# Two bias rows of a mixer sweep: from float32 products of depth one to bfloat16 products of depth three

**Profiler page.** One profiled execution on the slowest core, in us unless ns is written; L12 is line 12 of the kernel. 1 busy time (PEld: TensorE's weight loads), 2 busy tenths in 40 slices (PEclk: granted clock), 3 DMA queues, 4 the chain that ended last, 5 costly groups with the idle time before them and its releaser, 6 DMA issues.

```text
span 2588.8 us, 37451 instructions
## 1 busy us (share of the span) xinstructions
PE 2130.3 (82%) x10197; PEld 1612.4 (62%) x10198; DVE 1368.6 (53%) x3284; ACT 1042.2 (40%) x1622; POOL 1391.3 (54%) x1356
## 2 busy tenths in 40 slices
PE   0001886899999996599989999899999999999998
PEld 0000554566666664477777777787777777777777
DVE  9997774223233233355555555455555555555555
ACT  5433654242332422144343434343534444443446
POOL 4994777710002005665757575757575756666550
PEclk9999998899999997799999999999999999999999
DMA  3001342122122203333333332333333323333360
GB/s 106 0 0 34 109 125 77 31 85 64 66 97 81 81 25 92 94 95 90 104 86 102 92 103 84 102 90 102 86 103 91 102 85 96 94 86 102 93 68 11
DMA packets 138294, 209.41 MB, mean 81 GB/s; under 512 B 47548, under 2 KB 101168, under 8 KB 138032
## 3 DMA queue, kind: packets, MB, share of 16 engines
q0 software_dynamic: 55840, 133.15, 19.5%
q10 hardware_dynamic: 57228, 66.83, 8.0%
q1 hardware_dynamic: 25092, 7.73, 1.3%
HBM read 177.88 MB, written 29.21 MB: 80 GB/s over the span
## 4 chain that ended last, share of the span: by engine, by line
PE 55%; DVE 15%; issue 10%; ACT 8%; POOL 7%; DMA 3%; DVEq 1%; ACTq 1%; POOLq 0%; SPq 0%
PE ps L892 14%; POOL ring L362 7%; PE ps L847 7%; PE ps L839 7%; PE ps L922 4%; PE ps L924 3%; PE ps L923 3%; ACT h_h L667 3%; DMA ring<-xn_rows,gather_idx 2%; PE ps L948 2%; PE ps L821 2%; PE ps L949 2%; PE ps L950 2%; DVE wts L1142 2%; ACT whole L666 2%
## 5 line engine op out<-in xcount | busy, mean ns | idle before, releaser
L362 POOL DMA_INDIRECT ring<-xn_rows,gather_idx x1008 | 1000.0, 992 | 979.0 <-PE ps L892 408.1
L666 ACT ACTIVATE whole<-ps,bn_t,bn_s 128x512 f32<-128x512 f32 (+1 forms) x416 | 319.9, 769 | 810.5 <-PE ps L924 690.6
L892 PE MATMUL ps<-ring,select 128*128 x2000 | 505.6, 404 | 115.2 <-SPq L421 60.9
L892 PEld LDWEIGHTS ps<-ring,select 128*128 128x128 f32 x2000 | 372.2, 197 | 230.2 <-issue 177.2
L1328 DVE TENSOR_SCALAR select<-iota,row_of,recs 128x128 f32<-128x128 f32 x1000 | 300.3, 358 | 246.9 <-PE ps L892 172.7
L1374 DVE TENSOR_TENSOR h_l<-whole,h_h 128x512 fp32r<-128x512 f32 (+1 forms) x416 | 272.1, 672 | 203.2 <-ACT h_h L667 202.5
L667 ACT ACTIVATE h_h<-ps,bn_t,bn_s 128x512 fp32r<-128x512 f32 (+1 forms) x416 | 317.3, 763 | 0.0
L345 POOL DMA_INDIRECT edge_table<-units,adr x233 | 225.2, 967 | 102.9 <-issue 77.0
L1367 DVE SCALAR_TENSOR_TENSOR x<-ps,rt,x 128x256 f32<-128x256 f32 x392 | 163.2, 477 | 161.0 <-PE ps L950 161.0
L948 PE MATMUL ps<-ew_h,h_h 128*128 128x256 f32 x784 | 231.5, 295 | 4.6 <-DVE x L1367 4.6
L949 PE MATMUL ps<-ew_l,h_h 128*128 128x256 f32 x784 | 220.6, 281 | 0.0
(11 more groups left out here) (217 smaller groups left out, 3063.2 us busy)
## 6 DMA issues: line engine op xcount, KB each, us to landing
ring<-xn_rows,gather_idx POOLq DMA_INDIRECT x1008
xa<-in_x ACTq DMA_DIRECT2D x26, 512.0 KB, 3.6
xn_rows<-xa_n ACTq DMA_DIRECT2D x13, 512.0 KB, 3.0
xmid<-xmT ACTq DMA_DIRECT2D x13, 512.0 KB, 3.0
xmT<-xmid ACTq DMA_DIRECT2D x13, 512.0 KB, 5.9
xa_n<-xn_rows ACTq DMA_DIRECT2D x13, 512.0 KB, 6.4
cx<-xm_rows ACTq DMA_DIRECT2D x13, 512.0 KB, 4.8
xm_rows<-xa ACTq DMA_DIRECT2D x12, 512.0 KB, 3.4
```

The lines of the kernel that those rows point to most:

```text
L362: pool.indirect_dma_start(ring[:, j, :], None, xn_rows, bass.IndirectOffsetOnAxis(ap=gather_idx[:, half, j % HALF:j % HALF + 1], axis=0),) ...
L666: nc.scalar.activation(whole[:, half, 0:w], src_, func, **k)
L892: mm(ps[:, 6, 0:D], select[:, t, :], ring[:, bass.ds((q % (RING // GT)) * GT + t, 1), :], start=False, stop=False).then_inc(tiles_used, 1)
```

**Timings so far.**

- Time, median of 3 runs: 2594.06 us (2592.14 to 2597.83)
- Profiled execution: 2590.68 us, span 2588.8 us
- Granted TensorE clock, mean: 0.972
- TensorE busy: 2130.3 us, 82%
- VectorE busy: 1368.6 us, 53%
- ScalarE busy: 1042.2 us, 40%
- GpSimd busy: 1391.3 us, 54%

**Computes.**

```python
xn = _layernorm(x, axis=-1)
x = x + segment_sum(edge_weight[:, None] * xn[src], dst, 6250) + mixer(xn)
x = x + experts(_layernorm(x))

def mixer(fx):                                        # 8 heads of 32, HID = 1024
    x_mid = layernorm(fx, ln1_w, ln1_b) @ Wx.T + bx   # split into heads
    q, k, v = softmax(x_mid @ Wq.T, -1), softmax(x_mid @ Wk.T, -2), x_mid @ Wv.T
    h = (q @ (k.T @ v)) @ Wo.T + bo + fx
    y = layernorm(h, ln2_w, ln2_b)
    return gelu(y @ W1.T + b1) @ W2.T + b2 + h
```

**Modification.** Both biases are loaded into three partitions each. VectorE splits them once, ahead of the first sweep, into a bfloat16 part, the bfloat16 part of the rest, and the rest, and by columns of the identity puts part q into partition q. Each float32 product of depth one becomes a bfloat16 product of depth three, three rows of ones by the three parts. TensorE waits once for the split, ahead of the second sweep. There are four more small loads at the start.

```diff
-        bo_row = sb("bo_row", [1, D])
-        b2_row = sb("b2_row", [1, D])
...
+            bias_in, bias_of = mb("bias_in", [BIAS_PARTS, 2, D]), mb("bias_of", [BIAS_PARTS, 2, D])
+            bias_part = [mb(f"bias_part{q}", [BIAS_PARTS, 2, D], BF16) for q in range(BIAS_PARTS)]
+            bias_rows = mb("bias_rows", [BIAS_PARTS, 2, D], BF16)
+            bias_ones = mb("bias_ones", [BIAS_PARTS, P], BF16)
...
-                     (bx_s[:, :], bx), (b1_s[:, :], b1), (bo_row[0:1, :], bo), (b2_row[0:1, :], b2),
+                     (bx_s[:, :], bx), (b1_s[:, :], b1), *((bias_in[q:q + 1, r, :], a) for q in range(BIAS_PARTS) for r, a in enumerate((bo, b2))),
...
-                    ins = mm(tile(0, j), ones[0:1, :], bo_row[0:1, :], start=False, stop=True)
+                    ins = mm(tile(0, j), bias_ones[:, :], bias_rows[:, 0, :], start=False, stop=True)
...
-                    ins = mm(tile(6, j), ones[0:1, :], b2_row[0:1, :], start=False, stop=True)
+                    ins = mm(tile(6, j), bias_ones[:, :], bias_rows[:, 1, :], start=False, stop=True)
...
+            pe.wait_ge(bias_ready, 1)
...
             v.sem_inc(bn_ready, 2)
+            V.memset(bias_ones[:, :], 1.0)
+            link(V.tensor_copy(bias_part[0][:, :, :], bias_in[:, :, :]))
+            link(V.tensor_tensor(bias_of[:, :, :], bias_in[:, :, :], bias_part[0][:, :, :], ALU.subtract))
+            link(V.tensor_copy(bias_part[1][:, :, :], bias_of[:, :, :]))
+            link(V.tensor_tensor(bias_of[:, :, :], bias_of[:, :, :], bias_part[1][:, :, :], ALU.subtract))
+            link(V.tensor_copy(bias_part[2][:, :, :], bias_of[:, :, :]))
+            row = ident[0:BIAS_PARTS, 0:BIAS_PARTS]
+            link(V.tensor_scalar(bias_of[:, :, :], bias_part[0][:, :, :], row[:, 0:1], None, ALU.mult))
+            link(V.scalar_tensor_tensor(out=bias_of[:, :, :], in0=bias_part[1][:, :, :], scalar=row[:, 1:2],
+                                        in1=bias_of[:, :, :], op0=ALU.mult, op1=ALU.add))
+            V.scalar_tensor_tensor(out=bias_rows[:, :, :], in0=bias_part[2][:, :, :], scalar=row[:, 2:3],
+                                   in1=bias_of[:, :, :], op0=ALU.mult, op1=ALU.add).then_inc(bias_ready, 1)
```

More of the change, by code:

```diff
@@ L36 @@
 EW = LAYERS * EXP * KF
+BIAS_PARTS = 3
 HALF_AT = ((0, 0), (1, 0), (1, 1), (2, 1), (3, 0), (4, 0), (4, 1), (5, 1))
@@ L236, in build @@
         rows_ready, tiles_used, select_ready = sem("rows_ready"), sem("tiles_used"), sem("select_ready")
-        params, diag_zero, mix_done, ew_loaded, bn_ready = (
-            sem(n) for n in ("params", "diag_zero", "mix_done", "ew_loaded", "bn_ready"))
+        params, diag_zero, mix_done, ew_loaded, bn_ready, bias_ready = (
+            sem(n) for n in ("params", "diag_zero", "mix_done", "ew_loaded", "bn_ready", "bias_ready"))
         bn_var, bn_sd = sem("bn_var"), sem("bn_sd")
@@ L1443, in _ @@
             ahead(v, lambda: None, c_step, c_last)
-N_PARAMS = 25 + 3 * (P // HD)
+N_PARAMS = 23 + 2 * BIAS_PARTS + 3 * (P // HD)
 _OUT = ((N, D), "float32")
```

**Outcome.** Change in run time: -1.3%.

The changed kernel takes 2561.21 us (median of 4 runs, 2557.28 to 2563.72) against 2595.49 us (median of 4); the ratio is 0.9868 with a 95% interval of 0.9848 to 0.9887. The profiled execution has a span of 2557.2 us, 31.6 us less than before, at the same mean granted clock of 0.972.

The account below looks back on a forecast made before the run. The prediction took TensorE to bound the second sweep; -41 us from 101 bias products (-32 at a dearer switch) and +5 for the split gave -36 to -27, taken as -32: 2562 us, 2552 to 2575 in 8 of 10 cases.

Parts of the forecast that it names:

- the main mechanism: Second sweep, bound by TensorE: 101 bias products in `attend` and `down` each leave 0.41 us of its stream, 41 us in all.
- The price of a product: Bias product's start to the next stream on TensorE: 0.62 us in float32, 0.21 us in bfloat16, difference 0.41 us.
- Depth three should cost nothing.: Bias products of the second sweep: depth three instead of one adds no time, as it is the columns that stream.
- The dearer switch: Bias products before float32 streams: the bfloat16 hold may be 0.30 us instead of 0.21, making the gain 32 us, net -27.
- the upper end: Whole-kernel gain with the bfloat16 hold at 0.21 us: -41 + 5 = -36 us.
- The split: VectorE before the first statistics: eight operations of 4.8 us and a memset of 0.2, some 5 us onto the path in full.

**Why the prediction was right, and what its sum had wrong.**

The forecast was 2562 us, and 2561.2 us was measured; run again beside its predecessor, the changed kernel took 2550.7 against 2592.9 us, a gain of 42 us instead of 34. That repetition lies 1.3 us below the forecast range of 2552 to 2575. The direction and the main mechanism held. Some terms of the sum were off and cancelled, and that the first comparison fell so near 2562 is in part luck.

**The main cause.** The second sweep is bound by TensorE (busy 458.28 of 460 us after the change), and the change makes each of its 101 bias products cost 0.41 us of that stream instead of 0.82. From tile to tile in the attention step (two products of depth 128 and the bias product) it was 1.69 us before and 1.27 to 1.28 after; with the bias products left out it is 0.86. That makes 41 us, and the third sweep starts 38 us earlier after the delay of the split.

**The price of a product.** The prediction took it from the start of the bias product to the start of the next stream, 0.62 against 0.21 us. The difference of 0.41 was right, and with it the gain. The absolute prices were both 0.2 us too low, as a shallow product also lengthens the stream ahead of it. With the products left out the third sweep started 83 us earlier, where 52 to 63 were expected. TensorE's busy time could not show this: from 520 to 850 us it is 330.00 of 330 us both before the change and without any bias product, with 1284 instructions in the one and 1383 in the other.

**Why 0.41.** The prediction put it down to the columns of two float32 instructions and the gap behind them. At depth 128, where no break is left, a float32 product costs 0.43 us and a bfloat16 one 0.11: 0.32 of the 0.41 is type, by one bfloat16 instruction in place of two float32 ones. The other 0.09 is a shorter break: 0.82 - 0.43 = 0.39 us in float32, 0.41 - 0.11 = 0.30 in bfloat16. Some 0.2 us of it stand ahead of the product in both types (its stream of two deep products takes 1.06 us instead of 0.87), so the rest, 0.2 and 0.1 us, stands behind.

**"Depth three should cost nothing."** Against depth one this held: with the bfloat16 product at depth one the tile takes 1.27 us too. Against full depth it did not. The same products at depth 128, padded by zeros, brought the time to 2521.7 us, some 29 us below the changed kernel of the same comparison, and the float32 products at depth 128, without any split, to 2547.2 us, as good as the change. The shallow depth, unnoticed, was just under half of the old price (0.39 of 0.82 us).

The weight loads go with the break. At depth three the load of the bias weights starts only with its own product, after 0.33 us of idle PEld, and the next stream's load starts with that stream; at depth 128 it starts 0.21 us ahead. The Trainium skill states a rule that fits, under "Key Properties" in the page TensorEngine Tiling (Array Packing): "Changing tiling mode (not just tile) drains the TensorE". The traces agree in the break of 0.30 to 0.39 us that goes with the shallow depth and is gone at depth 128; that the mode of the array is what changes, no row here shows. In the Trainium skill's page TensorE: Matmul & The Clock Gate, the section "Why this matters for your kernels" has a single product of depth 32 take the same time as one of depth 128. No run here has a product of depth 32 or one by itself; between deep products these traces put one of depth three at 0.41 us against 0.11 at depth 128, and for that case the measurement decides.

**The dearer switch.** The prediction allowed 0.30 us instead of 0.21, as the product that it had read stood ahead of another type (shown as f32, but of one instruction where a float32 product is two), and so settled on -32 between -36 and -27. The switch was not dearer: 0.21 us stood before float32 streams as well, and the upper end was the right one.

**The split.** Forecast at 5 us, it delayed the first statistics by 5.25 us and the second sweep by 6.3. The start of the second sweep varies by about 1 us by itself: with the bias products left out, and nothing changed ahead of it, it came 0.9 us later than before. With the split put in alone the third sweep started 7.7 us later and the time rose by 0.10% (0.02 to 0.19%), 0.5 to 5 us. It lies on the path; its cost in the time is not known closer than that.

**Missed: the first step at the low clock.** The first attention step runs after idle time, at a granted clock of 0.50, the lower of the two levels (1.2 GHz), before the change. Windows over it, before the change and after:

```profile
445.00:471.00 26.00, 16.62 (x40) 9.82 (x40) 6.45 (x17) 3.48 (x6) 19.66 (x21) 0.50 0.03 3
```

```profile
445.00:471.00 26.00, 12.78 (x45) 8.71 (x44) 9.94 (x19) 3.72 (x5) 19.61 (x22) 0.70 0.09 23
```

A tile of the step, before the change and after:

```profile
450.15 2.07 PE L821 MATMUL ps<-kvw,hT 128*128 128x256 f32 x4 [1.17 <-ACT hT L573]
452.15 1.22 PE L822 MATMUL ps<-bo_row,ones 1*128 1x256 f32 x2
453.30 2.08 PE L821 MATMUL ps<-kvw,hT 128*128 128x256 f32 x4
```

```profile
456.50 2.07 PE L824 MATMUL ps<-kvw,hT 128*128 128x256 f32 x4 [1.17 <-ACT hT L576]
458.50 0.39 PE L825 MATMUL ps<-bias_rows,bias_ones 3*128 3x256 bf16 x1
458.82 2.08 PE L824 MATMUL ps<-kvw,hT 128*128 128x256 f32 x4
```

At that level a tile takes 3.15 us before and 2.32 after, so a product gains 0.83 us, twice the 0.41; and after the change the clock rose within the step (at about 461 us; before, the step ended slow). Between the first `queries` and the first `turn_y` 5.4 us were gained where 4 x 0.41 = 1.6 were counted. So at the start of the third sweep the sum is -41.4 - 3.7 + 6.3 = -38.8, and -38.4 is in the traces. Of the 3.7 us some 1.7 are the doubled gain. The other 2 go with where the clock rose, and that is not firm: when the changed kernel was run again it rose about 4 us later, only 3.7 us were gained in the step instead of 5.4, and the third sweep started 1.1 us later.

**Scatter in the third sweep.** In the first trace it took 6.8 us longer than before, which looked like a loss. Run again, the same kernel's took 8.7 us less, and over eight traces it lies between 1598.6 and 1612.8 us with no order by what was changed; why is not settled. The close hit of 2562 owes to that: by the start of the third sweep the change is worth some 38 us, and the two comparisons gave 34 and 42.

**What to carry to other kernels.**

Price an instruction in a stream by the period of what repeats with and without it, not from its own start to the next: a break ahead of it is otherwise booked to its neighbour. On a full TensorE stream, a product of depth one or three among products of depth 128 can cost more in the break than in its columns; padding its operands with zeros to the full depth cost little beside the space (one more memset of 0.27 us for the bfloat16 rows; a memset of 0.48 us and two small copies for the float32 ones), and did here as much as the change of type, and both together were best (0.9724 of the time before). Only depths one, three and 128 were run; where between three and 128 the break ends is not known. Where a stage that was not touched differs between two traces, repeat the trace before explaining it.

**What the runs showed of the hardware.**

A bfloat16 product's time did not depend on how shallow it was (1.27 us per tile at depth one, 1.27 to 1.28 at depth three), but on whether it was shallow among deep ones: 0.30 us of break in bfloat16 and, at depth one, 0.39 in float32, and none at depth 128. The weight load of a shallow product took no longer (0.09 us for 3x128, 0.10 for 128x128 in bfloat16); it was its overlap with the product before that was lost, and that of the load behind it. A switch between float32 and bfloat16 at full depth made no break that shows: 0.11 us from a bfloat16 product to the next float32 stream, and no more than that for the whole tile (0.98 us against 0.86 without a bias product). At the lower granted clock (0.50) a deep pair and a bias product took 3.15 us in float32 where they took 1.69 at 1.00.
